# Softmax by single row tiles in two attentions of a decoder, and a power over 11 columns instead of 15

**Trace summary.** One profiled execution on the slowest core, in us unless ns is written; L12 is line 12 of the kernel. 1 busy time (PEld: TensorE's weight loads), 2 busy tenths in 40 slices (PEclk: granted clock), 3 DMA queues, 4 the chain that ended last, 5 costly groups with the idle time before them and its releaser, 6 DMA issues. The chain is left out here.

```text
span 4267.3 us, 58183 instructions
## 1 busy us (share of the span) xinstructions
PE 3585.1 (84%) x17680; PEld 2768.9 (65%) x17680; DVE 2650.5 (62%) x7642; ACT 1636.0 (38%) x4202; POOL 1412.1 (33%) x2086
## 2 busy tenths in 40 slices
PE   6999994579947899999999999996499999998355
PEld 4766663455536788888888888885256655565343
DVE  4566663452227888888888888872666666666331
ACT  2344341113314454545555555441244444434121
POOL 0000000028813655555555555551111111111055
PEclk9999997669969999999999999998699999999566
DMA  2000003035520111111111111112000000000356
GB/s 73 0 0 0 0 0 96 17 90 84 84 72 18 39 25 38 25 39 25 41 27 38 37 28 41 23 21 65 1 1 0 0 0 0 0 0 0 93 122 143
DMA packets 221143, 149.99 MB, mean 35 GB/s; under 512 B 117296, under 2 KB 208848, under 8 KB 220400
## 3 DMA queue, kind: packets, MB, share of 16 engines
q1 hardware_dynamic: 195968, 113.58, 10.3%
q0 software_dynamic: 22848, 31.69, 4.5%
q10 hardware_dynamic: 2112, 2.10, 0.1%
HBM read 105.64 MB, written 41.61 MB: 35 GB/s over the span
## 5 line engine op out<-in xcount | busy, mean ns | idle before, releaser
L1870 DVE SCALAR_TENSOR_TENSOR dl_y<-ps,dl_taps,dl_y 128x255 f32<-128x255 f32 (+2 forms) x1536 | 652.4, 474 | 128.0 <-ACT dl_y L1766 123.8
L1601 PE MATMUL ps<-xnT,dl_wkqv 128*128 128x256 f32 x2048 | 541.3, 390 | 28.9 <-DVE dl_lp L1913 24.0
L1601 PEld LDWEIGHTS ps<-xnT,dl_wkqv 128*128 128x128 f32 x2048 | 367.4, 193 | 79.3 <-issue 38.2
L367 POOL TENSOR_TENSOR at_rs<-at_ss,mhalf 128x15 f32<-128x15 f32 x32 | 125.5, 3921 | 745.5 <-DVE at_ss L554 745.5
L1524 POOL TENSOR_TENSOR dl_rn<-dl_n,mhalf 128x4 f32<-128x4 f32 x128 | 173.4, 1354 | 546.3 <-DVE dl_n L1886 546.3
L453 PE MATMUL ps<-at_shared,at_v 128*128 128x256 f32 (+2 forms) x1280 | 316.3, 380 | 4.5
L1766 ACT ACTIVATE dl_y<-ps,dl_taps 128x256 f32<-128x256 f32 x512 | 260.2, 560 | 100.5 <-PE ps L1601 100.5
L429 PE MATMUL ps<-at_kT,at_qT 128*128 128x320 f32 (+2 forms) x1024 | 271.2, 397 | 2.8 <-ACT at_kT L659 2.8
L1542 POOL TENSOR_TENSOR dl_inv_u<-dl_inv_u,dl_inv_tmp 64x30 f32<-64x30 f32 (+14 forms) x480 | 259.9, 541 | 37.6
L453 PEld LDWEIGHTS ps<-at_shared,at_v 128*128 128x128 f32 (+1 forms) x1280 | 211.4, 191 | 89.5 <-issue 64.1
L443 PE MATMUL ps<-ident,at_probs 128*128 128x128 f32 (+1 forms) x1152 | 173.4, 283 | 96.1 <-DVE at_probs L588 92.9
(11 more groups left out here) (347 smaller groups left out, 7833.4 us busy)
## 6 DMA issues: line engine op xcount, KB each, us to landing
dl_grow<-decay_rows SPq DMA_DIRECT2D x128, 128.0 KB, 3.0
sp_wgu<-in_w1gu SPq DMA_DIRECT2D x12, 768.0 KB, 6.4
dl_wkqv<-in_w1kqv SPq DMA_DIRECT2D x16, 512.0 KB, 4.7
delta_diag<-dl_lp SPq DMA_DIRECT2D x512, 8.0 KB, 1.5
dl_diag<-delta_diag_tt SPq DMA_DIRECT2D x512, 8.0 KB, 1.7
moe_wgu<-in_w0gu SPq DMA_DIRECT2D x16, 448.0 KB, 11.6
sp_wd<-in_w1d SPq DMA_DIRECT2D x12, 384.0 KB, 7.6
dl_wo<-in_w1o SPq DMA_DIRECT2D x16, 256.0 KB, 4.0
```

What stands on the lines that cost most here:

```text
L1601: last = nc.tensor.matmul(bank(h, m // 2, (m % 2) * S, (m % 2 + 1) * S), wkqv[h][:, c, m * P:(m + 1) * P], k.xnT[:, c, u.seq * S:(u.seq + ...
L1870: last = nc.vector.scalar_tensor_tensor(y[h][:, m, back:S], bank(h, m // 2, (m % 2) * S, (m % 2 + 1) * S - back), taps[h][:, m, KC - 1 - b ...
```

**Old kernel.**

| | before |
|---|---|
| median of 3 runs | 4271.22 us (4268.65 to 4274.17) |
| profiled execution, its time and its span | 4269.09 us, span 4267.3 us |
| TensorE (PE) busy | 3585.1 us, 84% |
| VectorE (DVE) busy | 2650.5 us, 62% |
| ScalarE (ACT) busy | 1636.0 us, 38% |
| GpSimd (POOL) busy | 1412.1 us, 33% |
| first attention, 107 to 533 us | PE busy 392.64 of 426.00 us, granted clock 1.00 |
| cross attention, 3094 to 3520 us | PE busy 388.59 of 426.00 us, granted clock 1.00 |

**Task.**

```python
# layer 0, causal attention (x is 8 x 256 x 256)
q, k = _rope(q, cos, sin), _rope(k, cos, sin)
scores = jnp.einsum('bkgqd,bksd->bkgqs', qg, k) * scale
attn = jax.nn.softmax(scores + causal, axis=-1)
out = jnp.einsum('bkgqs,bksd->bkgqd', attn, v)
out.transpose(0, 2, 1, 3).reshape(B, S, H * HD) @ Wo

# layer 1, cross attention: keys and values of 256 tokens and 64 context tokens, no mask;
# q and k are normalised by their root mean square and weighted, then rotated
v = jnp.mean(jnp.square(x), axis=-1, keepdims=True)
w * (x * jax.lax.rsqrt(v + EPS))
```

**Change tried.** Scores, maximum, negated maximum, exponential, reciprocal, scaling and the transposes are signalled for each row tile of 128 queries, where before they were signalled for both row tiles of a head. VectorE runs the softmax of a pair of heads in a new order, and the key rotation, which stood between the scalings of heads 2 and 3, comes after both. GpSimd's power takes the context keys' column and the other ten columns in two instructions and leaves four unused columns out; the two memsets that filled them go.

```diff
 def invert_rms(h, u):
-    nc.gpsimd.tensor_tensor(rs[h][:, :, :], ss[h][:, :, :], k.mhalf[:, 0:KT * (G + 1)]..., ALU.pow)
+    nc.gpsimd.tensor_tensor(rs[h][0:CTX, TB, G:G + 1], ss[h][0:CTX, TB, G:G + 1], k.mhalf[0:CTX, 0:1], ALU.pow)
+    nc.gpsimd.tensor_tensor(rs[h][:, 0:TB, :], ss[h][:, 0:TB, :], k.mhalf[:, 0:TB * (G + 1)]..., ALU.pow)
 def score(h, u, r):
     for t in range(TB):
...
-    last.then_inc(s.scored[h], 1)
+        last.then_inc(s.scored[h], 1)
 def turn_probs(h, u, r):
-    pe.wait_ge(s.probs_ready[h], u * G + (r + 1))
-    for j in range(KT):
-        for t in range(TB):
...
+    pe.wait_ge(s.probs_ready[h], u * (G * TB) + (r * TB + 1))
+    for j in range(2 if cross else 1):
+        turn(j, 0)
+    pe.wait_ge(s.probs_ready[h], u * (G * TB) + (r * TB + 2))
+    for j in range(2):
+        last = turn(j, 1)
+    if cross:
+        for t in range(TB):
+            last = turn(2, t)
-def row_max(h, u, r):
-    link(h, u, f"max{r}", nc.vector.tensor_reduce(mx[h][:, b:b + TB], k.ps[h][:, b:b + TB, 0:NK], AX_X, ALU.max))
...
+def row_max(h, u, r, t):
+    link(h, u, f"max{r}{t}", nc.vector.tensor_reduce(mx[h][:, m:m + 1], k.ps[h][:, m, 0:nk], AX_X, ALU.max))
...
+def norm_probs(h, u, r, t):
+    link(h, u, f"inv{r}{t}", nc.vector.reciprocal(rden[h][:, m:m + 1], den[h][:, m:m + 1]))
+    nc.vector.tensor_scalar(probs[h][:, m, 0:nk], probs[h][:, m, 0:nk],
+                            rden[h][:, m:m + 1], None, ALU.mult).then_inc(s.probs_ready[h], 1)
+def softmax(h, u, r):
+    row_max(h, u, r, 0)
+    row_max(h, u, r, 1)
+    row_max(h, u, r + 1, 0)
+    norm_probs(h, u, r, 0)
+    row_max(h, u, r + 1, 1)
+    norm_probs(h, u, r, 1)
+    norm_probs(h, u, r + 1, 0)
+    norm_probs(h, u, r + 1, 1)
 def stage(h, front, back):            # VectorE
-    row_max(g, back, 0)
-    row_max(g, back, 1)
-    norm_probs(g, back, 0)
-    norm_probs(g, back, 1)
+    softmax(g, back, 0)
...
-    row_max(g, back, 2)
-    row_max(g, back, 3)
-    norm_probs(g, back, 2)
+    softmax(g, back, 2)
     rotate(h, front, TB)
-    norm_probs(g, back, 3)
     keep_probs(g, back, 2)
     keep_probs(g, back, 3)
 def exps(h, u, r):                    # ScalarE
-    act.wait_ge(s.max_ready[h], u * G + (r + 1))
     for t in range(TB):
+        act.wait_ge(s.max_ready[h], u * (G * TB) + (r * TB + t + 1))
...
-    last.then_inc(s.exp_done[h], 1)
+        last.then_inc(s.exp_done[h], 1)
```

More of the change, by code:

```diff
@@ L366, in invert_rms @@
                     pool.wait_ge(s.sq_done[h], u + 1)
-                    nc.gpsimd.tensor_tensor(rs[h][:, :, :], ss[h][:, :, :],
-                                            k.mhalf[:, 0:KT * (G + 1)].rearrange("p (t g) -> p t g", t=KT), ALU.pow)\
+                    nc.gpsimd.tensor_tensor(rs[h][0:CTX, TB, G:G + 1], ss[h][0:CTX, TB, G:G + 1], k.mhalf[0:CTX, 0:1], ALU.pow)
+                    nc.gpsimd.tensor_tensor(rs[h][:, 0:TB, :], ss[h][:, 0:TB, :],
+                                            k.mhalf[:, 0:TB * (G + 1)].rearrange("p (t g) -> p t g", t=TB), ALU.pow)\
                         .then_inc(s.rms_ready[h], 1)
@@ L375, in stage @@
                             invert_rms(h, front)
-                if cross:
-                    for h in range(2):
-                        nc.gpsimd.memset(ss[h][:, :, :], 1.0)
                 schedule(pool, stage)
@@ L434, in score, with turn @@
                                                     k.causb[:, :], start=False, stop=True)
-                    last.then_inc(s.scored[h], 1)
+                        last.then_inc(s.scored[h], 1)
                 def turn_probs(h, u, r):
-                    pe.wait_ge(s.probs_ready[h], u * G + (r + 1))
-                    for j in range(KT):
+                    def turn(j, t):
                         w = krows[j]
+                        return nc.tensor.transpose(slot(h, (r % 2) * 4 + pieces[j])[0:w, t * P:(t + 1) * P],
+                                                   probs[h][:, (r % 2) * TB + t, j * P:j * P + w], k.ident[:, :])
+                    pe.wait_ge(s.probs_ready[h], u * (G * TB) + (r * TB + 1))
[5 more added lines that the diff above has]
+                    if cross:
                         for t in range(TB):
-                            if cross or j <= t:
-                                last = nc.tensor.transpose(slot(h, (r % 2) * 4 + pieces[j])[0:w, t * P:(t + 1) * P],
-                                                           probs[h][:, (r % 2) * TB + t, j * P:j * P + w], k.ident[:, :])
+                            last = turn(2, t)
                     last.then_inc(s.probs_turned[h], 1)
@@ L507, in link @@
                     dve.wait_ge(chains[h], u * len(names) + (number + 1))
-                names = ["max0", "max1", "inv0", "inv1", "max2", "max3", "inv2", "inv3"]
+                names = [f"{a}{r}{t}" for r in (0, 2) for a, r, t in
+                         (("max", r, 0), ("max", r, 1), ("max", r + 1, 0), ("inv", r, 0), ("max", r + 1, 1),
+                          ("inv", r, 1), ("inv", r + 1, 0), ("inv", r + 1, 1))]
                 if cross:
@@ L565, in rms_keys @@
                     last.then_inc(s.turned_in[h], 1)
-                def row_max(h, u, r):
-                    dve.wait_ge(s.scored[h], u * G + (r + 1))
-                    b = (r % 2) * TB
+                def row_max(h, u, r, t):
+                    dve.wait_ge(s.scored[h], u * (G * TB) + (r * TB + t + 1))
+                    m = (r % 2) * TB + t
+                    nk = NK if cross else (t + 1) * P
+                    link(h, u, f"max{r}{t}", nc.vector.tensor_reduce(mx[h][:, m:m + 1], k.ps[h][:, m, 0:nk], AX_X, ALU.max))
@@ L570, in row_max @@
                     if cross:
-                        link(h, u, f"max{r}", nc.vector.tensor_reduce(mx[h][:, b:b + TB], k.ps[h][:, b:b + TB, 0:NK], AX_X, ALU.max))
-                        nc.vector.scalar_tensor_tensor(nb[h][:, b:b + TB], mx[h][:, b:b + TB], -1.0,
-                                                       esc[h][:, :, r], ALU.mult, ALU.mult).then_inc(s.max_ready[h], 1)
-                    else:
-                        for t in range(TB):
[L577 to L590, removed]
+                        ins_ = nc.vector.scalar_tensor_tensor(nb[h][:, m:m + 1], mx[h][:, m:m + 1], -1.0,
+                                                              esc[h][:, t, r:r + 1], ALU.mult, ALU.mult)
+                    else:
+                        ins_ = nc.vector.tensor_scalar(nb[h][:, m:m + 1], mx[h][:, m:m + 1], -scale, None, ALU.mult)
@@ new lines, in row_max @@
+                    ins_.then_inc(s.max_ready[h], 1)
+                def norm_probs(h, u, r, t):
+                    dve.wait_ge(s.exp_done[h], u * (G * TB) + (r * TB + t + 1))
+                    m = (r % 2) * TB + t
+                    nk = NK if cross else (t + 1) * P
+                    link(h, u, f"inv{r}{t}", nc.vector.reciprocal(rden[h][:, m:m + 1], den[h][:, m:m + 1]))
+                    nc.vector.tensor_scalar(probs[h][:, m, 0:nk], probs[h][:, m, 0:nk],
+                                            rden[h][:, m:m + 1], None, ALU.mult).then_inc(s.probs_ready[h], 1)
```

**Effect.** Change in run time: -0.44%.

The kernel takes 4256.21 us (median of 7 runs, 4247.07 to 4262.86) against 4271.22 us before (7 runs, 4268.65 to 4277.98); the ratio is 0.9956, interval 0.9943 to 0.997. It is faster by 0.44%; the forecast was 4281 us, 4244 to 4306.

A forecast was written before the change was run, and what follows sets the result against it. TensorE was taken to set the pace in both attentions, losing time waiting for scaled probabilities. Cross attention +8 us over 32 stages, first attention +5, unoverlapped ends giving back 3, made 4281 us, range 4244 to 4306.

The forecast's parts named there:

- TensorE's waits for the probabilities turn into waits of the mix: Both attentions: the mix's copies stand behind the key rotation on VectorE, so the transposes' gain becomes a wait of the mix.
- the other side of the forecast: Probability waits fall by half, neither squares nor copies end a stage: some 37 us go, kernel near 4234; faster had chance 0.30.
- First pair of heads in the cross attention, -0.25 us a stage: Cross attention, first pair of heads: each stage was to become 0.25 us shorter.
- Second pair, +0.5 us a stage: Cross attention, from the second pair of heads: about 0.5 us more a stage, with the key rotation behind all four scalings.
- 1.3 us of added VectorE work a pair: Cross attention, VectorE: four more small links per pair, with another reduction and scaling start, add about 1.3 us.
- The rotation 1.2 us later, the squares and the sums after it: Cross attention: key rotation about 1.2 us later; ScalarE's squares, the sums, GpSimd's power, keys' scaling and query and key transposes follow.
- The power gives 0.5 us back: GpSimd's power, 3.92 us before, was estimated at 3.4 in two instructions over 11 columns, so 0.5 us comes back.
- First attention, +0.15 us a stage, 5 us: First attention, where VectorE arrives late at the second pair: about 0.15 us more a stage, so +5 us.
- The unoverlapped ends give back 3 us: The unoverlapped ends were to take 3 us off the sum.

**Why the prediction was wrong.**

The kernel became faster by 15 us, and a loss of 10 was forecast; that the wide range around it (4244 to 4306 us) holds the measured time is no merit of its sum. The main cause of the gain is the cross attention, which the trace shows 15.9 us shorter (910.73 against 926.59 us), and in it two parts that add up. GpSimd's shorter power alone, in the otherwise old kernel, cuts its stage from 28.23 to 27.98 us and the kernel to 4266.76 us (0.9985 of the kernel before beside it, which took 4273.99 us). The softmax by row tiles alone, with the old power, cuts the stage to 28.15 us and the kernel to 4269.18 us (0.9989, its interval reaching 1.0). Together they give 27.90 us. The row tiles' 0.08 us is itself what is left of two opposite effects: with the short power and the key rotation left between the heads, they cut the stage from 27.98 to 27.62 us, and the late rotation takes 0.28 of these 0.36 us back.

By stretches, the 29 stages of steady work give 9.7 us, of which 7.1 are seen with the power alone and 2.5 with the row tiles alone. The first two stages give 1.6 us, of which 1.35 are one projection that took 2.40 instead of 3.75 us, as TensorE's clock rose one projection earlier (granted clock from 3060 to 3070 us 0.84 against 0.67); that this is the change's doing isn't shown. The end, from GpSimd's last token copy to the last output projection, gives 4.6 us. Of that end, part isn't the change's: in the profile of the kernel before TensorE's granted clock was 0.85 from 3940 to 3960 us, so that it ran for a part of this stretch at 1.2 GHz, after waits of 1.43 and 2.30 us; with the power alone it was 1.00, all at 2.4 GHz, in the same place, after the same waits (1.43 and 2.29 us). That end took 55.66 us there, against 58.46 before and 53.87 after, and 53.89 with the row tiles and the old power. So 1.8 us of the end go to the row tiles. The first attention gives 1.65 us.

Step by step:

- *TensorE's waits for the probabilities turn into waits of the mix.* Right: in the cross attention the 50.6 us of waits before the transposes of the probabilities left the list, and 34.2 us of waits before the mix are new. In the first attention it is so only in part, as the weight loads' waits for the probabilities fell from 51.3 to 41.1 us there. So the other side of the forecast, in which half of these waits goes and 37 us with it, didn't come about either, though more than half of them went.
- *First pair of heads in the cross attention, -0.25 us a stage.* About right: from the scores of head 0 to those of head 2 it went from 9.79 to 9.60 us.
- *Second pair, +0.5 us a stage.* This step failed, in its size and so in the sign of the whole: from the scores of head 2 to the transposes of queries and keys it went from 15.17 to 15.03 us, 0.14 less: 0.10 us more up to the squares' sums, and 0.24 less behind them, where the power stands. With -0.14 in the place of +0.5 the forecast's own sum gives 4261 us. (Its terms, a rotation 1.2 us later and 0.5 us back from the power, make 0.7 and not 0.5; where the rest went it didn't say.)
  - *1.3 us of added VectorE work a pair.* Too much. Without the rotation the chain from the first maximum to the last scaling went from 4.05 us (3501.25 to 3506.49, less 1.19 of rotation) to 4.50 (3493.32 to 3497.82); with the 0.30 us of waiting that went away this is 0.75 us of work. A reduction with its negated maximum repeats every 0.62 us, as the next reduction starts before the small instruction ends. The forecast also counted the start of another scaling, but the number of scalings didn't change: before, each head already took two (one for each row tile). By the Trainium skill (Vector Engine (DVE) Microarchitecture Reference, section 5.2) an instruction costs 1.04 ns a column and about 75 ns besides; the slope agrees, as the reduction over 320 columns fewer took 0.33 us less. By that, an estimate for the six added instructions of a pair is 0.45 us; the 0.75 us seen here are more. In the trace after, an instruction that waits for the result of the one before it starts 0.04 us behind that one's end (3493.85, behind 3493.81), one that doesn't 0.06 us ahead of it (3493.95, ahead of 3494.01).
  - *The rotation 1.2 us later, the squares and the sums after it.* The rotation came 0.68 us later; 0.44 us of that reached the squares and only 0.10 us the sums, because both had slack: before, the squares had started behind ScalarE's copy of head 2's probabilities, and the sums behind a VectorE copy that waited 0.64 us for head 3's transposes. After, both copies are done in time. The forecast has no term for this slack. The path itself is real: with the rotation put back between the heads the cross attention's stage fell from 27.90 to 27.62 us, and with the rotation moved alone, without row tiles, it grew from 28.23 to 28.86 us.
  - *The power gives 0.5 us back.* It gave 0.25 us, half, and all of it on the path, since the stage fell by just that with the power alone. Forecast as an offset to a larger loss, it became three quarters of the steady gain.
- *First attention, +0.15 us a stage, 5 us.* The stage grew by 0.03 us, and the whole attention became 1.65 us shorter by its ends. The row tiles cost 0.20 to 0.28 us a stage, but the later rotation gives nearly as much back: with the rotation moved alone, without row tiles, the stage fell from 19.765 to 19.60 us, and with row tiles and the rotation left between the heads it was 20.04 us.
- *The unoverlapped ends give back 3 us.* Near in size, in part by luck: the cross attention gave 1.6 us at its start, most of them the projection at the higher clock, and some 1.8 us at its end; in the first attention the ends gave 2.5 us, 1.9 of them behind the last token copy.

The profiled spans differ by 13.5 us and the two attentions by 17.5; the rest of the program took 4 us more, and the profile of the kernel with the row tiles and the old power, whose cross attention begins 15 us later than that of before, shows that the blocks between vary by that much from one execution to another. The readings above therefore go by the attentions' own stretches.

**What to carry to other kernels.**

A saving on an engine that idles most of the time can be worth all it saves, when a chain through it releases the bottleneck once a stage: GpSimd was busy for a third of the span, and 0.25 us of its work was 0.25 us of the stage. Work that is moved later costs only what is left after the slack of each consumer, so follow the chain to the last wait before summing. The same move can help one stage and hurt another: the late rotation gains 0.25 us a stage in the first attention and costs 0.28 in the cross attention, and the two kernels' totals (4256.21 and 4256.91 us) don't show it. No run combined the late rotation in the first attention with the early one in the cross attention; from 0.28 us over 29 stages an estimate of what that would give is 8 us.

**What the runs showed of the hardware.**

GpSimd's power didn't cost by the column: 64 x 1 took 1.73 us, 128 x 10 right behind it 1.96, and 128 x 15 took 3.92. The Trainium skill (GPSIMD Engine Reference, section 2.1) puts an instruction's dispatch at tens of cycles, one indirect call; 1.73 us for one column is far more, and GpSimd's copy of 128 x 128 took 0.28 us. It isn't the idle time before: the 64 x 1 took 1.73 us after 14.00 and after 23.44 us of idling, and the layer norms' power over 128 x 4 took 1.01 us after 3.50 and after 127.84 us. Nor is it the shape alone: in the block between the attentions the same 128 x 4 took 1.40 us most times and 1.01 in some. Whether the values make the difference stays open, as no run varied them.

TensorE's clock rose one projection earlier in the start of the cross attention in all three kernels with row tiles: the first projection behind the key transposes took 2.30 to 2.45 us there and 3.75 to 3.78 us in the three with whole heads, the scores after it 2.32 to 2.54 us in all. The granted clock from 3060 to 3070 us was 0.67 before and 0.84 with the whole change, a mix of 1.2 and 2.4 GHz in both; ahead of that TensorE had waited 10.07 and 9.82 us. The work ahead of it was the same, so what sets that moment isn't shown.
